# 43 unread TensorE products placed between the scan and the expert slots of a one-core Mamba and mixture-of-experts layer

## The edit

`keep_busy(bank, n, cols, at)` gives TensorE n float32 products of the identity with the first `cols` columns of `skip`, a tensor of constants (the diagonals of the skip weights). They go to a PSUM bank that holds nothing needed at the time, and nothing reads them. 43 of them stand at the places that the diff shows (one call runs 4 times in its loop, one 3 times). One wait is new ahead of `route(1)` (on the last `add_layer`, whose bank is written), and the addition of the `b2` product to the residual now signals after each of its two halves, so that three products can be written to bank 1 between them.

```diff
--- before.py
+++ after.py
@@ -263,6 +263,7 @@
         h_t = [ln_flat[:, H * i:H * (i + 1)].rearrange("p (a b) -> p a b", b=P) for i in range(2)]
         H_BANKS = (0, 4)
         OUT_BANKS, XT_BANKS, R_BANKS = (3, 5), (0, 3), (2, 7)
+        IDLE_BANK, LAST_BANK = 5, 7
         gate_t = ln_flat[0:E, 0:TOK]
         by_et = [ln_flat[:, TOK + E * TILES * i:TOK + E * TILES * (i + 1)] for i in range(8)]
         tot, run_tot, offs, not_first = (m.rearrange("p (e t) -> p e t", e=E) for m in by_et[0:4])
@@ -1055,8 +1056,7 @@
 
             for first, bank, n in ((5, 0, 3), (0, 3, 5)):
                 part = resid[:, 2 * first:2 * (first + n), :].rearrange("p (a b) c -> p a (b c)", b=2)
-                last = v.tensor_tensor(part, part, ps[:, bank:bank + n, B2_AT:B2_AT + 2 * C], ALU.add)
-            last.then_inc(s_acc, 1)
+                v.tensor_tensor(part, part, ps[:, bank:bank + n, B2_AT:B2_AT + 2 * C], ALU.add).then_inc(s_acc, 1)
 
 
             def relu(s, half):
@@ -1092,7 +1092,7 @@
             for g in range(NG):
                 dve.wait_ge(s_back[g], 16)
                 if g == 0:
-                    dve.wait_ge(s_acc, 1)
+                    dve.wait_ge(s_acc, 2)
                 if g:
 
                     tiles = slice(TG * g, TG * (g + 1))
@@ -1694,6 +1694,14 @@
                         dtu_transposes(dtu, t, T_BANK * GT)
 
 
+            def keep_busy(bank, n, cols=DB * P, at=0):
+
+                for _ in range(n):
+                    mm(ps[:, bank, at:at + cols], ident[:], skip[:].rearrange("p a b -> p (a b)")[:, 0:cols], start=True, stop=True,
+                       skip_group_check=True)
+
+            pe.wait_ge(s_dtu_t, 2 * TG * NG)
+            keep_busy(T_BANK, 3)
             pe.wait_ge(s_yv, NG)
             def y_transposes(g):
 
@@ -1752,13 +1761,21 @@
             out_product(2)
             out_product(3)
             x_g_transposes(0)
+            keep_busy(T_BANK, 1)
             x_g_transposes(1)
+            keep_busy(T_BANK, 1, P)
             route(0)
+            keep_busy(T_BANK, 1)
             x_g_transposes(2)
+            pe.wait_ge(s_added, NG)
+            keep_busy(IDLE_BANK, 1, P)
             route(1)
+            keep_busy(IDLE_BANK, 1)
             x_g_transposes(3)
             route(2)
+            keep_busy(IDLE_BANK, 1, 2 * P)
             route(3)
+            keep_busy(IDLE_BANK, 11)
 
             pe.wait_ge(s_hots, 1)
             hot_cols = hots.rearrange("p t e -> p (t e)")
@@ -1774,17 +1791,24 @@
             pe.wait_ge(s_gt, 4)
             pe.wait_ge(s_counted, 1)
             for i in range(TILES):
+                if i % TG == 0:
+                    keep_busy(B2_BANKS[-1], 1, 2 * P, B2_AT)
                 bank = B2_BANKS[i // 2]
                 mm(ps[:, bank, B2_AT + C * (i % 2):B2_AT + C * (i % 2 + 1)], gate_t[:, P * i:P * i + P], b2_sb[:], start=True, stop=True,
                    skip_group_check=True)
 
+            keep_busy(LAST_BANK, 6, P)
             pe.wait_ge(s_hot_a, 1 + TOP)
             for i in range(TOP * TILES):
                 if i % PART == 0:
+                    if i:
+                        keep_busy(LAST_BANK, 2, P)
                     pe.wait_ge(s_place, i // PART + 1)
                 last = mm(ps[:, 2, 0:2 * SLOTS], hot_b[:, i, :], hot_a[:, i, :, :].rearrange("p h b -> p (h b)"), start=i == 0, stop=i == TOP * TILES - 1)
             last.then_inc(s_held, 1)
             pe.wait_ge(s_acc, 1)
+            keep_busy(1, 3)
+            pe.wait_ge(s_acc, 2)
 
             w2_all = w2.rearrange("p e a b -> p (e a b)")
 
@@ -1829,6 +1853,7 @@
             pe.wait_ge(s_bias, 1)
             pe.sem_inc(s_o2, 1)
             x_transposes(0, 0)
+            keep_busy(1, 1, 2 * P)
             first_product(0, 0)
             x_transposes(1, 1)
```

## The program it belongs to

```python
h = tok_ref(x, ...)                               # embedding, selected sub-positions, positions
h = h + attn_ref(layernorm(h), ...)               # below
h = h + ffn_ref(layernorm(h), ...)                # below

# attn_ref
xi, z = split(layernorm(x, g_in, b_in) @ W_in)
u = silu(depthwise_conv1d(xi))
y = merge[0] * scan_forward(u) + merge[1] * scan_backward(u)    # h = exp(dt*A)*h + dt*u*B; y = h.C + u*D
out = (layernorm(y, g_out, b_out) * silu(z)) @ W_out + x

# ffn_ref
logits = x @ router_w.T + bias(x) + 0.02 * unit(x @ probe_w.T) @ unit(router_emb).T + ...
g, idx = top_k(logits, 2);  gates = softmax(g)
for each expert e:                                # 8 of them
    hid = square(max(x @ W1[e] + b1[e], 0))
    acc += gates[:, e] * (hid @ W2[e] + b2[e])
```

## Baseline

| what | value |
|---|---|
| time, median of 3 (lowest to highest) | 889.51 us (889.0 to 890.55) |
| span of the profiled execution | 887.3 us |
| TensorE busy over the span | 786.0 us (89%) |
| VectorE, ScalarE, GpSimd busy | 721.1, 651.6, 525.6 us |
| granted TensorE clock, 560 to 600 us | 1.00 |
| granted TensorE clock, 606 to 609, 609 to 612, 612 to 615 us | 1.00, 0.57, 0.50 |
| granted TensorE clock, 636 to 639, 639 to 642, 642 to 663 us | 1.00, 0.69, 0.50 |
| granted TensorE clock, 666 to 669, 669 to 672, 672 to 687 us | 0.75, 0.81, 0.50 |
| granted TensorE clock, 690 to 860 us (the slots) | 1.00 |
| TensorE busy, 603 to 606, 606 to 609, 609 to 612 us | 1.70, 0.54, 1.39 us of 3 |
| TensorE busy, 633 to 636, 636 to 639, 639 to 642 us | 2.19, 2.63, 2.03 us of 3 |

### One profiled run, no edit

How to read it: one execution, slowest core, us unless ns; L and a number is a source line. 1 busy time by engine, 2 the same in 40 slices (tenths; PEclk the granted TensorE clock), 3 DMA queues, 4 the chain that set the end, 5 groups by cost and what they waited for, 6 DMA issues and landing times.

```text
span 887.3 us, 16729 instructions
## 1 busy us (share of the span) xinstructions
PE 786.0 (89%) x6072; PEld 707.1 (80%) x6073; DVE 721.1 (81%) x890; ACT 651.6 (73%) x1275; POOL 525.6 (59%) x339
## 2 busy tenths in 40 slices
PE   2899868899989999989999899996957999999990
PEld 0333348899989999989999899996856899999990
DVE  4786999799998999998999999999947555555554
ACT  1567999999999999999999899992422544444422
POOL 7030007899978999879999699892001444444420
PEclk9999879999999999999999999998955999999995
DMA  3123004473756555746646457376540111111106
GB/s 78 14 85 65 7 24 148 103 199 128 178 179 159 148 177 145 207 130 149 208 125 177 151 138 206 109 173 224 167 145 14 45 44 44 41 44 41 44 23 222
DMA packets 46502, 104.44 MB, mean 118 GB/s; under 512 B 16496, under 2 KB 25224, under 8 KB 46440
## 3 DMA queue, kind: packets, MB, share of 16 engines
q1 hardware_dynamic: 35784, 74.67, 25.7%
q0 software_dynamic: 8352, 27.07, 15.4%
q10 hardware_dynamic: 2304, 1.87, 0.7%
HBM read 83.78 MB, written 19.82 MB: 117 GB/s over the span
## 4 chain that ended last, share of the span: by engine, by line
PE 51%; DVE 20%; ACT 17%; POOL 5%; issue 4%; DMA 2%; ACTq 0%; DVEq 0%; POOLq 0%; SPq 0%
PE ps L1497 16%; DVE arena L869 9%; PE ps L1825 8%; PE ps L1643 8%; ACT arena L1319 6%; PE ps L1808 6%; ACT arena L1302 4%; POOL arena L621 4%; PE ps L1813 4%; ACT arena L1305 2%; PE ps L1530 2%; PE ps L1533 1%; PE ps L1742 1%; DVE stats L670 1%; ACT arena L1327 1%
## 5 line engine op out<-in xcount | busy, mean ns | idle before, releaser
L621 POOL TENSOR_TENSOR arena<-arena 128x1024 f32<-128x1024 f32 x192 | 395.3, 2285 | 120.5 <-DVE arena L869 117.1
L869 DVE TENSOR_TENSOR_SCAN arena<-arena,ps 128x1024 f32<-128x1024 f32 x192 | 426.4, 2277 | 20.7 <-PE ps L1643 18.0
L1497 PE MATMUL ps<-ident,arena 128*128 128x128 f32 (+3 forms) x2626 | 350.2, 280 | 57.5 <-DVE arena L708 16.7
L1497 PEld LDWEIGHTS ps<-ident,arena 128*128 128x128 f32 (+3 forms) x2626 | 299.6, 143 | 83.6 <-issue 26.3
L1319 ACT ACTIVATE arena<-arena,neg_a 128x510 f32<-128x510 f32 x384 | 240.9, 706 | 0.1
L625 POOL DMA_INDIRECT arena<-x_rows,arena x39 | 37.8, 970 | 155.9 <-DVE arena L1052 75.9
L1643 PE MATMUL ps<-arena,ln_in 128*128 128x128 f32 x768 | 102.7, 277 | 0.0
L1643 PE MATMUL ps<-arena 128*128 128x128 f32 x768 | 102.4, 277 | 0.0
L1643 PEld LDWEIGHTS ps<-arena,ln_in 128*128 128x128 f32 x768 | 94.6, 194 | 0.0
L1643 PEld LDWEIGHTS ps<-arena 128*128 128x128 f32 x768 | 94.2, 193 | 0.0
L1825 PE MATMUL ps<-arena,ln_in 128*128 x468 | 82.7, 327 | 0.8 <-DVE arena L1083 0.8
(11 more groups left out here) (215 smaller groups left out, 875.1 us busy)
## 6 DMA issues: line engine op xcount, KB each, us to landing
arena<-b_rows SPq DMA_DIRECT2D x64, 512.0 KB, 4.1
arena<-ws SPq DMA_DIRECT2D x16, 576.0 KB, 7.0
arena<-wf POOLq DMA_DIRECT2D x16, 576.0 KB, 8.0
arena<-hf POOLq DMA_DIRECT2D x16, 576.0 KB, 7.4
summed_first<-arena SPq DMA_DIRECT2D x8, 576.0 KB, 5.4
summed_second<-arena SPq DMA_DIRECT2D x8, 576.0 KB, 6.3
arena<-summed_second SPq DMA_DIRECT2D x8, 576.0 KB, 6.4
gates_dram<-arena SPq DMA_DIRECT2D x4, 768.0 KB, 3.5
```

The costliest lines, as they stand in the source:

```text
L621: g_.tensor_tensor(state[i % STATES], state[i % STATES], c_bc[u % C_BUFS], ALU.mult).then_inc(s_mul, 1)
L869: v.tensor_tensor_scan(o, a, x, 0.0, ALU.mult, ALU.add).then_inc(s_scan, 1)
L1497: return mm(o, src, ident[at:at + parts, at:at + parts], start=start, stop=True, is_transpose=True, skip_group_check=True)
```

## Expected

Between scan and slots no engine was taken as full, with TensorE on the path where its clock is low. Gains of 1.1, 4.1 and 0.7 us sum to 5.9 us, less a little for added instructions: 884.0 us, range 882.3 to 887.0.

## Measured

The edit cost 0.52% of the run time.

With the 43 products the kernel takes 894.47 us against 889.32 us before, both medians of 9; the ratio is 1.0052, with a 95% interval of 1.004 to 1.0064. It is slower, by 5.2 us, and outside the range that was given. The profiled execution has a span of 893.0 us against 887.3.

A forecast was written before the change was run, and what follows sets the result against it.

The forecast's parts named there:

- the part from the norms to the place table: Norms, top two and places: VectorE's, at no TensorE clock; of its 1.2 us wait for one-hot products 0.7 us goes.
- a little for instructions added: Unsized deduction from the summed gain of 5.9 us, for the instructions that the change adds.
- If the gaps are filled I expect the clock to stay at 2.4 GHz: Between scan and slots: added products mostly fall into gaps of 0.4 to 2.3 us, keeping TensorE off 1.2 GHz.
- The dip after the scan: Second group's 12 transposes: 1.47 us at full clock against 2.79 us, of which 1.1 us is gained.
- the one in the router: Routes at full clock: the router's end moves from 653.86 to near 649.8 us, a gain of 4.1 us.
- The first slots: The first slot waits for gathers, so nothing is gained there.
- The way to the other side: Clock falls all the same at second group's transposes and routes: about 4.5 us more, 894 us; chance of slower 0.06.

## Afterwards

### Why the prediction was wrong

**The cause of the loss.** Sixteen of the unread products stand in the stage of the products of the gates with `b2` and the one-hot products: four among the former, six behind them, six among the latter. There the clock fell to 1.2 GHz while TensorE was working without a break, and the 16 took 9.0 us on the path, with VectorE waiting 11.1 us at the end of the stretch, for the one-hot products, where it had waited 1.2. With these 16 taken out of the changed kernel it took 883.8 us instead of 894.5, so the 27 others together gain 5.5 us in the median; with these 16 alone put into the kernel before it took 900.5 us instead of 889.3. It takes both the 16 and the low clock: with the 16 taken out the clock fell in this stage too, and VectorE waited 0.8 us; with the 16 in and the clock held at 1.00 (below) it waited 1.5 us.

**Why the clock fell there.** The products with `b2`, also 16, use 8 of the array's 128 rows. Replaced by products of the same 192 columns over 128 rows, with all 43 unread products left in, the granted clock stayed at 1.00 in this stretch, which took 11.2 us instead of 20.8, and the kernel 883.6 us. The same replacement in the kernel before held the clock at 1.00 through the 16 products and brought them from 8.34 to 5.47 us. TensorE's gap of 1.7 us ahead of the stage was the rival: filled with three more unread products, all but 0.4 us of it, it put the fall off from 2 to 5 us after the start of the stage, and the kernel took 891.9 us. So the gap counts a little and the 8-row products decide. Rows are not the whole of it: shortly after 647 us the clock of the changed kernel fell in the last route as well, whose products are of 96 rows and 41 columns, with no gap on TensorE since 639.1 us. The Trainium skill, "TensorE: Matmul & The Clock Gate", Part 1, has the clock follow how busy TensorE has been recently. By the records of this trace TensorE was busy for 3.00 of every 3 us from 663 to 681 us, and the clock was 0.50 for most of it, so busy time as a profile counts it did not tell. The Trainium skill, "TensorE: Matmul & The Clock Gate", Part 3, says that with fewer than 128 rows most of the array sits idle. The two replacements fit that, with the clock at 1.00 over 128 rows where it was 0.50 over 8; that idle parts of the array are what lowers the clock is not shown by a run.

**The step that failed.** The prediction took the part from the norms to the place table as VectorE's, on which TensorE's clock has no bearing, and let 0.7 us of a wait of 1.2 us go. The 16 products added to TensorE in that part stood in its sum only within "a little for instructions added". That wait was short because the old kernel's TensorE work there, 10.5 us, just fitted beside VectorE's. At 2.4 GHz the larger TensorE work fits (11.2 us with the products over 128 rows, and VectorE waits 1.5 us); at 1.2 GHz it is 20.8 us and sets the pace. "If the gaps are filled I expect the clock to stay at 2.4 GHz" looked at gaps alone. The profile before had the warning: the clock fell at 671 us, in the middle of the `b2` products, with TensorE busy and no gap since their start at 668.5 us. Its timeline and two windows (start and end us, length, busy us of TensorE, its weight loads, VectorE, ScalarE and GpSimd, granted clock, DMA share, GB/s):

```profile
668.52 8.34 PE L1778 MATMUL ps<-b_sb,ln_in 8*128 8x192 f32 x32 [0.68 <-ACT ln_in L1433]
669.00:672.00 3.00, 3.00 (x17) 3.00 (x16) 2.83 (x10) 0.15 (x1) 0.00 (x0) 0.81 0.00 0
672.00:675.00 3.00, 3.00 (x11) 3.00 (x10) 3.00 (x3) 1.37 (x2) 0.00 (x0) 0.50 0.00 0
```

Instead of the forecast gain of 0.7 us this stage lost 10.25 us: it could start 6.3 us earlier than before, and VectorE's read of the one-hot products at its end came 3.95 us later.

**What was right.** The dip after the scan went, the one in the router shrank to the last microsecond of the routes (and ran on to 650.5 us on unread products), and the end of the last route came 5.9 us earlier; the forecast for the two stages was 1.1 and 4.1 us, together 5.2. The forecast of 884.0 us is near what the kernel takes when the stage of the `b2` and one-hot products is put right in either way: 883.8 us without its 16 unread products, 883.6 us with the 128-row products. The gain of 0.7 us forecast for VectorE's wait there is not reached in either trace: the wait of 1.2 us became 0.8 us without the 16 and 1.5 us with 128 rows. But the clock in the router isn't safe: without the 16 unread products of the `b2` stage, four of ten executions took 889 us, and the profiled one of these shows 0.50 from 639 to 658 us with the router's unread products in place.

**The first slots.** It was forecast that they wait for gathers, so that nothing is gained there. They passed on the delay of 3.9 us unchanged, and lost 1.6 us more (+5.5 us at the third slot), the second slot's first product taking 2.66 us in place of 1.57 at a clock of 0.61 to 0.82. TensorE had been nearly idle from 691.3 to 694.6 us, where the kernel before waited 1.45 us at the like place. Without the last four unread products it took 2.90 us, at a clock that had been down since 687 us, so taking them out doesn't help. The other traces fit the gap as the cause: where TensorE waited both for the second slot's transposes and for its product (1.2 and 1.7 us) the product took 2.66 us in the changed kernel and 2.90 us with the gap ahead of the `b2` stage filled; where it waited once, for 1.7 us with the 128-row products and for 1.2 us without the 16, it took 1.58 and 1.57 us. No run changed that gap alone.

**The way to the other side.** The prediction named 894 us for the case that the clock stays low in the second group's transposes and among the routes. In the trace it was at 1.00 there up to 647 us, and those stages ended 5.9 us early. That the number is near is luck; the mechanism is another.

### What to carry to other kernels

Work added to hold a clock up is free only where the engine would have stood idle at the clock that it really gets; before adding it, read the granted clock in the stretch itself, and multiply everything there, old and new, by two wherever the clock may be low. Where the clock falls while the engine shows as busy, look at the shape of the instructions before filling gaps: in the `b2` stage products over 8 rows did not hold it, those over 128 rows did, and in the router it fell under products of 96 rows and 41 columns. Put fillers ahead of a wait that is there anyhow, not between products that another engine awaits, and time such a change in many executions, as it may hold the clock in some and not in others.

### What the runs showed of the hardware

- Sixteen float32 products of 192 columns over 8 rows took 8.34 us and the clock fell during them; over 128 rows they took 5.47 us and it stayed at 1.00.
- Both kernels of that comparison had the same idle times ahead of these products (9.2 us, then 0.7 us right before them), and the clock had risen to 1.00 in both; it fell about 2.4 us into the 8-row products and in none of the 128-row ones. Filling a gap of 1.7 us ahead of the 8-row products of the changed kernel put the fall off from 2 to 5 us.
- In the changed kernel the clock also fell shortly after 647 us, under products of 96 rows and 41 columns, with TensorE recorded as busy without a pause since 639.1 us.
- The same code up to the end of the router ran there at 1.00 up to 647 us in the profiled execution of the changed kernel, and at 0.50 from 639 us on in that of the one without the 16 products.
